# The value matmuls of an attention step moved from two half-width bursts into one full-width burst

**Profile.** One profiled execution on the slowest core, in us unless ns is written; L12 is line 12 of the kernel. 1 busy time (PEld: TensorE's weight loads), 2 busy tenths in 40 slices (PEclk: granted clock), 3 DMA queues, 4 the chain that ended last, 5 costly groups with the idle time before them and its releaser, 6 DMA issues.

```text
span 1299.5 us, 27039 instructions
## 1 busy us (share of the span) xinstructions
PE 1167.4 (90%) x9360; PEld 568.2 (44%) x9393; DVE 904.0 (70%) x2086; ACT 841.1 (65%) x1530; POOL 345.9 (27%) x628
## 2 busy tenths in 40 slices
PE   2888999999999999999999998989889999999990
PEld 2531222222222222222222223778767777777770
DVE  3778999999999999999999950254554253644021
ACT  2422878888887888888878787334656466465440
POOL 4331010121210302112103032040724547632404
PEclk9865999999999999999999999989989999999995
DMA  9331000000100101001000311444312322321312
GB/s 321 131 129 39 8 27 28 20 24 27 43 27 3 43 28 35 16 21 43 28 2 18 111 39 42 114 126 110 111 46 61 89 66 78 92 77 49 98 34 73
DMA packets 84859, 80.37 MB, mean 62 GB/s; under 512 B 10590, under 2 KB 70294, under 8 KB 84729
## 3 DMA queue, kind: packets, MB, share of 16 engines
q1 hardware_dynamic: 75004, 61.42, 15.6%
q0 software_dynamic: 8192, 16.79, 4.4%
q10 hardware_dynamic: 1536, 0.43, 0.2%
HBM read 42.53 MB, written 35.69 MB: 60 GB/s over the span
## 4 chain that ended last, share of the span: by engine, by line
PE 54%; DVE 28%; ACT 5%; issue 5%; POOL 3%; DMA 3%; SPq 1%; POOLq 0%; DVEq 0%; ACTq 0%
DVE mpart L1399 22%; PE psum L925 11%; PE psum L959 10%; PE psum L1113 5%; PE psum L1091 5%; PE psum L898 5%; PE psum L1104 3%; PE psum L1010 3%; PE psum L1146 2%; POOL v_all L571 2%; PE psum L938 1%; PE psum L1164 1%; ACT probs L707 1%; PE psum L1094 1%; PE psum L1076 1%
## 5 line engine op out<-in xcount | busy, mean ns | idle before, releaser
L1399 DVE TENSOR_REDUCE mpart<-psum 128x1 f32<-128x512 f32 x1024 | 628.1, 683 | 17.1 <-PE psum L898 16.0
L692 ACT ACTIVATE probs<-psum 128x512 f32<-128x512 f32 x1024 | 551.9, 596 | 116.2 <-PE psum L959 109.2
L898 PE MATMUL psum<-ring 51*128 51x512 bf16 x1024 | 364.6, 399 | 27.9 <-DVE mpart L1399 18.8
L959 PE MATMUL psum<-ring 51*128 51x512 bf16 x1024 | 320.8, 384 | 5.0 <-DMA ring<-nmT 4.7
L925 PE MATMUL psum<-probs,v_all 128*9 128x256 f32 x4096 | 311.6, 382 | 0.4 <-ACT oT L680 0.4
L504 POOL TENSOR_TENSOR pool_pause<-ident 128x1 f32<-128x1 f32 x172 | 35.0, 204 | 610.4 <-DVE mx L1406 554.7
L707 ACT ACTIVATE probs<-psum 128x512 f32<-128x512 f32 x168 | 97.9, 595 | 134.8 <-PE psum L1104 82.0
L571 POOL DMA_INDIRECT v_all<-outs_dram,row_of x128 | 122.9, 960 | 177.6 <-DMA outs_dram<-probs 134.1
L898 PEld LDWEIGHTS psum<-ring 51*128 51x128 bf16 x1024 | 87.1, 93 | 154.7 <-DVE mpart L1399 151.1
L959 PEld LDWEIGHTS psum<-ring 51*128 51x128 bf16 x1024 | 67.5, 93 | 198.2 <-ACT probs L692 160.7
L925 PEld LDWEIGHTS psum<-probs,v_all 128*9 128x9 f32 x4096 | 64.4, 88 | 149.9 <-issue 98.3
(11 more groups left out here) (204 smaller groups left out, 1014.8 us busy)
## 6 DMA issues: line engine op xcount, KB each, us to landing
probs<-rows_dram SPq DMA_DIRECT2D x48, 256.0 KB, 3.0
outs_dram<-probs SPq DMA_DIRECT2D x48, 256.0 KB, 2.4
rows_dram<-ring SPq DMA_DIRECT2D x12, 512.0 KB, 6.2
qk_parts_dram<-attn SPq DMA_DIRECT2D x8, 768.0 KB, 3.6
ring<-qk_parts_dram SPq DMA_DIRECT2D x64, 96.0 KB
ring<-qk_parts_dram SPq DMA_DIRECT2D x64, 64.0 KB
x_sb<-_attn_hidden_states_dram SPq DMA_DIRECT2D x4, 512.0 KB, 7.0
ring<-qk_parts_dram SPq DMA_DIRECT2D x64, 32.0 KB
```

What stands on the lines that cost most here:

```text
L692: act.activation(probs[:, step % PSLOTS, h, :], psum[:, S_BANK + n % S_RING, :], ACT.Exp).then_inc(exp_done, 1)
L898: pe.matmul(psum[:, A_BANK + j % A_RING, :], ring[rows, g, 0, h % HH, q0:q0 + P], ring[rows, g, 1, h % HH, kh * BANK:(kh + 1) * BANK], sta ...
L959: pe.matmul(psum[:, S_BANK + n % S_RING, :], ring[rows, g, 1, h % HH, s * P:(s + 1) * P], ring[rows, g, 0, h % HH, half * QH:(half + 1) * ...
L1399: return dve.tensor_reduce(mpart[:, y % 2, kh, h, qt:qt + 1], psum[:, A_BANK + j % A_RING, :], AX.X, ALU.max).then_inc(amax_done, 1)
```

**Timings so far.**

| what | value |
|---|---|
| median of 3 runs | 1300.45 us (1299.96 to 1301.75) |
| the profiled execution, its own time | 1301.36 us |
| its span | 1299.5 us |
| TensorE (PE) busy, whole span | 1167.4 us, 90% |
| VectorE busy, whole span | 904.0 us, 70% |
| ScalarE busy, whole span | 841.1 us, 65% |
| VectorE busy, 400 to 600 us (inside the attention) | 195.29 of 200 us |
| TensorE busy, 400 to 600 us | 192.07 of 200 us, granted clock 1.00 |
| ScalarE busy, 400 to 600 us | 165.72 of 200 us |

**Computes.**

```python
xn = _layernorm(x, axis=-1)
x = x + _L0_attn_ref(xn, ...) + _L0_ffn_ref(xn, ...)
...
def _L0_attn_ref(hidden_states, Wq, bq, Wk, bk, Wv, bv, Wo, bo):
    ...
    q = q * SCALE
    scores = jnp.einsum('bqhd,bkhd->bhqk', q, k)
    probs = jax.nn.softmax(scores.astype(jnp.float32), axis=-1).astype(scores.dtype)
    out = jnp.einsum('bhqk,bkhd->bqhd', probs, v).reshape(b, s, d)
    return out @ Wo.T + bo
```

**Change tried.** The eight value matmuls of a step (four heads, two halves of 256 queries) become four of 512 queries, issued together behind the four score blocks of the next step. Step 1 of a turn has no such burst; its turn comes behind the second block of step 2, as before. ScalarE's copy of the output of the turn before moves from behind the third exponential of step 1 to behind the first.

```diff
@@ ScalarE, attention
-                            if h == 2 and s == 1 and b * Z + z >= 1:
+                            if h == 0 and s == 1 and b * Z + z >= 1:
                                 copy_out(b * Z + z - 1)
@@ TensorE
-            def values(step, part):
+            def values(step):
 
                 y, s = step // KT, step % KT
                 b, z = y // Z, y % Z
-                if part == 0:
-                    pe.wait_ge(exp_done, (step + 1) * GH)
-                    if s == 0 and y:
-
-                        pe.wait_ge(o_copied, y)
-                cols = slice(part * QH // 2, (part + 1) * QH // 2)
+                pe.wait_ge(exp_done, (step + 1) * GH)
+                if s == 0 and y:
+
+                    pe.wait_ge(o_copied, y)
                 v = v_all[:, b, :].rearrange("p (t h w) -> p t h w", t=KT, h=H)
                 for h in range(GH):
 
-                    t = pe.matmul(psum[32 * h:32 * h + VW, PV_BANK, cols], v[:, s, z // HALVES * GH + h, :],
-                                  probs[:, step % PSLOTS, h, cols], start=(s == 0 and part == 0), stop=(s == KT - 1),
-                                  skip_group_check=True)
-                if part == 1:
-                    t.then_inc(pv_done, 1)
+                    t = pe.matmul(psum[32 * h:32 * h + VW, PV_BANK, :], v[:, s, z // HALVES * GH + h, :],
+                                  probs[:, step % PSLOTS, h, :], start=(s == 0), stop=(s == KT - 1))
+                t.then_inc(pv_done, 1)
@@ TensorE, attention
                             if h == 1 and s == 2:
-                                values(step - 2, 0)
-                            if h == 1 and step >= 2:
-                                values(step - 2, 1)
+                                values(step - 2)
                         if step and s != 1:
-                            values(step - 1, 0)
+                            values(step - 1)
...
-            for step, part in ((B * Z * KT - 2, 1), (B * Z * KT - 1, 0), (B * Z * KT - 1, 1)):
-                values(step, part)
+            values(B * Z * KT - 1)
             turn_out(B * Z - 1, B * Z)
```

**Effect.** The kernel now needs 2.7% more time.

The change made the kernel slower: 1342.34 us median (1333.14 to 1342.7, 4 runs) against 1301.1 us for the kernel before in the same comparison, a ratio of 1.0273 with a 95% interval of 1.023 to 1.0317. The forecast side is right, but the time lies above the range: 41 us were lost where 14 were forecast.

A forecast was written before the change was run, and what follows sets the result against it. VectorE's row maxima were taken to set the attention's pace. Stalls of 13 us over 29 turns plus 1 or 2 us in the last two gave about +14 us: 1314 us, range 1299 to 1329 us.

The forecast's parts named there:

- The burst costs what two adjoining halves cost: Value matmuls of a step: one burst takes 0.98 us, as two adjoining halves do, saving 0.12 us of TensorE a step.
- The maxima set the pace, and a burst plus what stands beside it outlasts three banks in steps 2 and 4: Attention turns: stalls of 0.48 us behind step 4 (2.32 against 1.84) and 0.34 us in step 2 (3.40 against 3.06).
- An ordinary step just holds: Other attention steps: TensorE away from the maxima 1.73 us, within three maxima of 0.61 us (1.84 us), so no stall.
- The stalls sum to 13 us in 29 turns: Turns with maxima: 0.82 us of stalls a turn in place of 0.36, times 29 turns, gives 13 us.
- The last two turns lose 1 or 2 us: Last two attention turns, without maxima: may lose 1 or 2 us more to ScalarE's ring.
- The strongest way to the other side: Attention turns: TensorE gets far enough ahead that 0.36 us stalls vanish in 29 turns, near 1290 us; chance of faster 0.15.

**Why the prediction had the side right and the size wrong.**

The main cause of the slowdown is the length of time for which TensorE now leaves VectorE's ring of three PSUM banks unfed. The row maxima on VectorE set the pace of the attention; in an ordinary turn they stood still for TensorE 0.37 us before the change and 1.22 us after it, and all turns with maxima together grew from 641.0 to 669.4 us: 28.4 of the 41.0 us. Doing the four transposes of step 4 between two pairs of blocks, and not right behind the burst, left TensorE's work as it was and took the stall there from 0.61 to 0.15 us and those turns to 655.6 us. With only half of each burst computed, a turn at full clock took 20.14 us in place of 21.55. The second cause is TensorE's clock: 12.6 us in the last two turns. The forecast failed in two steps: it allowed TensorE too long an absence (1.84 us, where about 1.65 were free), and it put the clock of the last two turns at nothing.

Point by point:

- **The burst costs what two adjoining halves cost.** Right: 0.98 us.
- **The maxima set the pace, and a burst plus what stands beside it outlasts three banks in steps 2 and 4.** Right, in both places. The sizes were low: 0.48 us was forecast behind step 4 and VectorE stood idle for 0.61; 0.34 us in step 2, and 0.22 + 0.39 came. The 0.22 us are of the other part of the change, ScalarE's earlier copy, which delays the exponentials that the second block of step 2 waits for: with the copy put back alone this stall was gone and the turn 0.20 us shorter.
- **An ordinary step just holds: 1.73 us away from the ring against an allowance of 1.84.** This step failed by little, and often. The absence was right: 1.73 us in the kernel before, 1.74 in an ordinary step after. The allowance was too long. It counted three maxima of 0.61 us from the moment a bank comes free. But the next maximum starts 0.60 us after the one ahead of it, which takes 0.68 us, so 0.08 us of it have passed when the bank comes free; and a maximum starts some 0.07 us after its block is written (515.50 and 515.57 us in the kernel before). That leaves 3 x 0.60 - 0.08 - 0.07, by this estimate 1.65 us. An ordinary step then lacks 0.09 us, and behind three bursts of an ordinary turn one maximum does start 0.70 us after the one ahead, as it did in the kernel before behind its one pair of adjoining halves: two maxima there take 1.40 us in place of 1.29. Behind step 4 the absence was 2.33 us (bank free at 534.80 us, the next block written at 537.13), against a forecast of 2.32; less 1.65 that is 0.68 us, and the maximum there starts 1.28 us after the one ahead in place of 0.60. With only half of each burst computed, the maxima of the ordinary steps are 0.60 us apart again. ScalarE's three banks close a loop of the same 2.50 us a step through the same burst; what that ring adds was not separated.
- **The stalls sum to 13 us in 29 turns.** Mis-sized: the turns with maxima lost 28.4 us, 0.95 us a turn in the mean (28.4 over 30) where 0.46 was forecast: 0.82 us of stalls, less the 0.36 of the kernel before. (That 0.36 divides 10.0 us by 28 turns; the stretch has 27, which changes nothing.) In an ordinary turn 1.12 us came: 0.20 of the 0.66 too many are the earlier copy's, and the other 0.46, the burst's, fit the allowance that was too long in steps 2 and 4 and in the ordinary ones.
- **The last two turns lose 1 or 2 us.** The term that failed most: 16.1 us. At full clock the longer step costs 3.5 us (40.5 in place of 37.0 us). The other 12.6 us are the clock, which the forecast left out: it counted only a longer step at the same clock. The change takes the half burst out of step 1 of each turn, and in the first turn without row maxima nothing else fills that step: TensorE was busy 1.77 of 3 us, and behind it the clock stood at 0.51 for 35 us. Putting halves back for one single step ahead of it, and ScalarE's copy of that one turn at its old place, filled the hole (2.66 of 3 us); the clock stayed at 1.00, and the kernel took 1329.35 us (1327.96 to 1330.14). With the copy put back alone, in all turns, the clock held there as well, at 2.07 of 3 us, and the kernel took 1330.71 us (1327.68 to 1335.38). So in the profiled executions the fall came only where that step had no half burst and the copy came early. The Trainium skill says in "TensorE: Matmul & The Clock Gate", Part 1, that "the default state is throttled, and activity releases the throttle"; the fall to 0.51 behind the step with 1.77 of 3 us agrees with it.
- **The strongest way to the other side**, that the earlier copy and the time saved on TensorE would take the stalls away: little of it came. Of the two stalls of an ordinary turn the one at its end (0.19 us) went, the one behind step 4 grew from 0.18 to 0.61 us, and the earlier copy added one.

What stays open: the same hole didn't always bring the clock down. With the transposes moved, the profiled execution had 1.77 of 3 us in that step as well, and its clock held; one of the four executions of the changed kernel took 1333.14 us, 9 us less than the others; and one execution of six took 1334.54 us with the transposes moved. With half of each burst left out the clock fell behind a step that was busy for 2.30 of 3 us, more than the 2.07 behind which it held. In the profiled executions the clock of the last two turns fell only where that step was thinner than in the kernel before, and held in both where the step was filled; but what decides between two thin steps, and whether the half burst alone would have kept the clock, was not settled.

**What to carry to other kernels.**

Before joining two pieces of work on an in-order engine, ask how long the engine will then be away from each ring that it feeds, with everything that stands right behind the joined piece, and set that against the ring's depth times the reader's pace, less the part of the next read that has passed when a bank comes free and the time from a written block to its read (here 0.15 of 1.80 us). Look at every ring that the wait passes. A view that merges instructions hides stalls of 0.1 us, so read the starts one by one behind the place that is to become the rule. Work that is off the path can move into a gap between two feeds at little price, as the four transposes did. And where a change empties a step of TensorE work, read the granted clock behind that step, not only in the stretch that the change was meant for.

**What the runs showed of the hardware that was not expected.**

- A hole in one step, TensorE busy 1.77 of 3 us, was followed by 35 us at half clock in the changed kernel, which cost 12.6 us; with half a burst in that step and ScalarE's copy later in it (2.66 of 3 us) the clock stayed at 1.00.
- Being busy didn't bring the clock back at once. With halves in the last two turns TensorE shows as busy 53.74 of 54 us and the granted clock was 0.51 over them, so the sentence of the Trainium skill on activity releasing the throttle ("TensorE: Matmul & The Clock Gate", Part 1) isn't borne out by the busy time that this profile counts; there the measurement decides.
- Less work on TensorE did not bring the time down to that of the kernel before: with half of each burst left out, a turn at full clock was the shortest of all (20.14 us, 20.43 in the kernel before), and yet the kernel took 1327.84 us against 1305.12, with the clock at 0.57 and 0.51 in stretches of 12 and 42 us.
